# Taking the attention score products of an audio tower over 64 rows instead of 128

**Profile.** The page is one execution under the profiler, slowest core; times in us unless marked ns, Lnnn a source line. Parts: engine busy times, 40 slices in busy tenths (PEclk is TensorE's granted clock), DMA queues, the critical chain, the costliest instruction groups (busy, mean ns, idle before and its releaser), DMA issues.

```text
span 346.8 us, 5322 instructions; the slowest of 8 cores (342.2 to 346.8 us)
## 1 busy us (share of the span) xinstructions
PE 310.0 (89%) x1964; PEld 252.0 (73%) x1964; DVE 215.3 (62%) x637; ACT 185.5 (53%) x387; POOL 79.9 (23%) x106
## 2 busy tenths in 40 slices
PE   1858997978698998999999999999999999989992
PEld 1856976855476554779798997798975655889992
DVE  2157246576999875655424676889999735474322
ACT  0325542546737647664276753786676667474440
POOL 6447901104363004105000101151630000000000
PEclk9989999899969999999999999999999998999997
DMA  6970000000000000000000000000000000000001
GB/s 151 316 259 23 1 3 0 0 0 3 0 0 1 2 0 2 0 2 1 3 0 2 0 2 7 15 2 0 3 0 0 3 2 22 0 2 0 3 0 44
DMA packets 3330, 7.57 MB, mean 22 GB/s; under 512 B 428, under 2 KB 2408, under 8 KB 3048
## 3 DMA queue, kind: packets, MB, share of 16 engines
q1 hardware_dynamic: 3178, 7.17, 7.0%
q10 hardware_dynamic: 126, 0.06, 0.1%
HBM read 6.48 MB, written 0.75 MB: 21 GB/s over the span
## 4 chain that ended last, share of the span: by engine, by line
PE 59%; DVE 23%; ACT 8%; POOL 3%; DMA 2%; issue 2%; SPq 1%; DVEq 0%
PE PC L993 7%; DVE MX L1357 6%; PE P L906 5%; PE P L742 5%; PE P L890 4%; ACT ET L1112 3%; PE P L681 3%; PE P L867 3%; PE P L752 3%; PE P L993 3%; DVE KZ L1341 3%; PE P L682 3%; PE P L683 3%; PE P L708 3%; PE P L780 2%; DMA XX<-in_x 2%
## 5 line engine op out<-in xcount | busy, mean ns | idle before, releaser
L1357 DVE TENSOR_REDUCE MX<-P 124x1 f32<-124x367 f32 x96 | 44.4, 530 | 2.4 <-PE P L867 2.1
L1112 ACT ACTIVATE ET<-P 124x372 f32<-124x372 f32 (+1 forms) x96 | 39.8, 496 | 6.6 <-PE P L906 5.3
L993 PE MATMUL PC<-W,G 128*124 128x128 f32 x288 | 37.4, 273 | 0.3 <-ACT G L1141 0.3
L993 PEld LDWEIGHTS PC<-W,G 128*124 128x124 f32 x288 | 35.9, 186 | 2.0 <-ACT G L1141 1.1
L1141 ACT ACTIVATE G<-PC,C 128x372 f32<-128x372 f32 x48 | 26.9, 574 | 17.3 <-PE PC L683 17.1
L906 PE MATMUL P<-Q,KZ 128*124 128x372 f32 (+1 forms) x96 | 32.5, 394 | 2.4 <-DVE Q L1368 1.3
L867 PE MATMUL P<-KZ,Q 128*124 128x372 f32 x96 | 32.3, 406 | 0.1
L607 POOL TENSOR_TENSOR smA<-smA,POWER 124x3 f32<-124x3 f32 (+1 forms) x12 | 12.2, 1021 | 83.0 <-DVE smA L1264 59.5
L641 POOL TENSOR_TENSOR smB<-smB,POWER 124x3 f32<-124x3 f32 x8 | 7.2, 897 | 97.1 <-DVE smB L1173 97.1
L1446 DVE SCALAR_TENSOR_TENSOR HC<-PC,CB,HC 124x128 f32<-124x128 f32 x72 | 20.7, 344 | 12.1 <-PE PC L993 11.7
L906 PEld LDWEIGHTS P<-Q,KZ 128*124 128x124 f32 (+1 forms) x96 | 16.5, 183 | 15.9 <-ACT ET L1112 10.1
(11 more groups left out here) (208 smaller groups left out, 702.3 us busy)
## 6 DMA issues: line engine op xcount, KB each, us to landing
WS<-in_split_w SPq DMA_DIRECT2D x1, 1536.0 KB, 15.0
W<-in_weights SPq DMA_DIRECT2D x1, 1280.0 KB, 18.2
W<-in_weights SPq DMA_DIRECT2D x1, 896.0 KB, 10.8
XX<-in_x SPq DMA_DIRECT2D x8, 95.5 KB, 4.3
FW<-in_ffw SPq DMA_DIRECT2D x1, 514.5 KB, 11.7
WS<-in_split_w SPq DMA_DIRECT2D x1, 512.0 KB, 8.1
out<-HC SPq DMA_DIRECT2D x4, 124.0 KB
W<-in_weights SPq DMA_DIRECT2D x1, 448.0 KB, 5.6
```

Source lines behind the costliest of these rows:

```text
L993: mm = pe.matmul(tm((e + 1) % 2, k.PC)[:, c, :], chunk(k.G1[:, (2 * e + j) % 4, :], c), w("w2", 2 * e + j), start=(j == 0), stop=(j == 1))
L1112: s.activation(l.ET[0:rows, h % ET_HEADS, k, :], l.P[0:rows, st_bank(i), 0:NT], ACT.Exp, scale=FACTOR).then_inc(l.exp1.sem, 1)
L1357: v.tensor_reduce(l.MX[:, u // CH, u % CH:u % CH + 1], l.P[0:TP, (1 + u) % 3, 0:L], AX.X, ALU.max)\
```

**Old kernel.**

| what | before |
|---|---|
| measured time, median of 3 runs | 349.43 us (348.12 to 350.06) |
| the profiled execution's own time | 348.63 us |
| its span, slowest core (3) | 346.8 us |
| spans of the 8 cores | 342.2 to 346.8 us |
| TensorE busy | 310.0 us, 89% |
| VectorE busy | 215.3 us, 62% |
| ScalarE busy | 185.5 us, 53% |
| GpSimd busy | 79.9 us, 23% |

**Computes.**

```python
# x: (b, s, 128), 8 heads of c = 16 features
qkv = (x @ qkv_w.T + qkv_b).reshape(b, s, 8, 3, 16)
q, k, v = qkv[..., 0, :], qkv[..., 1, :], qkv[..., 2, :]
scores = einsum('bshc,bthc->bhst', q, k) / sqrt(16)
attn = softmax(scores, axis=-1)
ctx = einsum('bhst,bthc->bshc', attn, v).reshape(b, s, 128)
return ctx @ out_w.T + out_b
```

**Change tried.** Both score products read rows 0 to 63 for even heads and rows 64 to 127 for odd heads, of the stationary and of the moving operand alike. `KZ` keeps its shape, but its other 64 rows are neither cleared nor read, and the waits on `presets` count one step less. The order of all other work is unchanged.

```diff
+def half(h):
+    return slice(64 * (h % 2), 64 * (h % 2) + 64)
...
-            l.presets = sig("presets", 2)
+            l.presets = sig("presets", 1)
...
                     yield "b.presets"
-                    g.memset(l.KZ[:, :, :].bitcast(F32), 0.0).then_inc(l.presets.sem, 1)
                     g.memset(l.V[:, :, :, HD + 1:32], 0.0)
                     g.memset(l.V[:, :, :, HD:HD + 1], 1.0)
                     g.memset(l.M[:, :, :, :], 0.0).then_inc(l.presets.sem, 1)
...
-                            pe.wait_ge(l.presets.sem, 2)
+                            pe.wait_ge(l.presets.sem, 1)
...
-                        pe.matmul(l.P[0:TP, (1 + u) % 3, 0:NT], chunk(l.Q[:, h // 2, :], c), l.KZ[:, h, :],
+                        pe.matmul(l.P[0:TP, (1 + u) % 3, 0:NT], chunk(l.Q[half(h), h // 2, :], c), l.KZ[half(h), h, :],
                                   start=True, stop=True).then_inc(l.s1_mm.sem, 1)
...
-                        pe.matmul(l.P[0:keys(k), st_bank(i), 0:NT], chunk(l.KZ[:, h, :], k, keys(k)), l.Q2[:, h // 2, :],
+                        pe.matmul(l.P[0:keys(k), st_bank(i), 0:NT], chunk(l.KZ[half(h), h, :], k, keys(k)),
+                                  l.Q2[half(h), h // 2, :],
                                   start=True, stop=True).then_inc(l.st_mm.sem, 1)
...
-                    if p == 0:
-                        v.wait_ge(l.presets.sem, 1)
...
                 yield "b.maxT"
                 v.wait_ge(l.s1_max.sem, l.s1_max.through(n))
-                v.wait_ge(l.presets.sem, 2)
+                v.wait_ge(l.presets.sem, 1)
```

**Effect.** Change in run time: +5.8%.

The changed kernel takes 368.53 us (median of 4 runs, 367.53 to 372.42), against 348.89 us (348.12 to 350.06) for the kernel before beside it: a ratio of 1.058, 95% interval 1.050 to 1.066. It is slower by 19.6 us, outside the range that was given. Ratios here are worked out from fast runs alone, those in which no die of the chip lags, and can differ a little from the quotient of two medians. The profiled execution took 372.42 us, and the span of its slowest core (0) is 370.6 us.

What follows compares the result with a forecast made beforehand. It took as bounds a short early wait of TensorE, later TensorE's own order with the maxima and exponentials that free its banks. The sum was 349.4 - 1.3 - 0.8 = 347.3 us, range 343.5 to 352.5.

Steps and rivals of the forecast that it cites:

- the granted clock of TensorE: TensorE's clock over the whole kernel: the prediction does not mention it and gives it no term in the sum.
- the changes of form: TensorE emptying between 64-row and 128-row products, about 0.1 us at some 60 expert-stage borders: 6 us, 353 us; slower had chance 0.25.
- The clearing: Second lane's 2.58 us memset beside the normalisation: removal takes about 1.3 us off the path; first lane's worth nothing.
- Products no shorter, some side by side: Score products of 372 columns: none shorter, but neighbouring even and odd heads may run side by side, 0.8 us in all.

**Why the prediction was wrong.**

The prediction was 347.3 us, 2.1 us faster than before; the kernel became 19.6 us slower, 368.5 us against 348.9. The step that failed is that the sum took the granted clock of TensorE as the same before and after, a term of nothing without a reason. A second term, the changes of form, was left out of the sum though its price was known.

**The main cause is the clock of TensorE: with the 64-row score products it was at its low level, half of the full clock, for 67 us of a core's span instead of 20 us (means of eight cores).** The changes between 64-row and 128-row products cost time besides. (Products of 64 rows use half of TensorE's array; a change from them to products of 128 rows or back is called a change of form here.) The two traces can be matched product by product, 1,964 on each core, and the growth of the distances between them sorted by the clock (worked out from the records, means of eight cores):

```
                                                     growth
ahead of the first score product                    -1.5 us
behind it, full clock in both kernels               +4.0
behind it, full clock before and low clock after   +18.0
behind it, the rest                                 +0.5
```

The sum is 21.0 us, and the profiled execution is the slowest of the four. So some 18 of the 21 us fall where the changed kernel alone has the low clock, and 4 us are the changes of form at the full clock, less what products side by side give back. The 18 us hold changes of form too. How much they add there is not shown, but the rate gives no sign of much: over the whole kernel such stretches grew by 0.37 us for each us that they last (18.9 / 50.5), and in the kernel with 72 rows below, which has no change of form, by 0.36 (11.8 / 32.9).

Runs with one of the two costs each show that both exist. With only 72 rows read in every score product, a number at which the form doesn't change, the mean clock fell from 0.960 to 0.985 down to 0.922 to 0.946, and the kernel took 359.5 us, 10.5 us more. With all rows read except in the first product of each of the 42 runs of score products, the clock stayed at 0.966 to 0.985 and the kernel took 357.6 us, 8.7 us more. With nothing but the second lane's clearing moved to an idle time it took 0.9 us less by the ratio (0.2 us more to 1.9 us less), 347.5 us. The product of the three ratios, 1.031 x 1.027 x 0.9975 = 1.056, is near the measured 1.058, but that is partly luck: the changed kernel had the low clock for longer than the one with 72 rows (67 us against 46, means of eight cores), and at the full clock it lost only 4.0 us behind the first score product, where the kernel with 42 products of 64 rows lost 7.7.

**The clearing: right in kind, the size within the scatter.** The prediction read that GpSimd's memset held up a normalisation (4.41 us instead of 0.86), and priced its removal at the 1.3 us that TensorE stood idle, not at the memset's 2.58. The first score product comes 1.3 us earlier in TensorE's time (median of 8 cores), and TensorE has no idle time in front of the transposes of that normalisation any more. As a gain in the kernel's time it is not shown, as the interval of the ratio with the clearing moved reaches 1.0005. The Trainium skill, SBUF — State Buffer, Terms, says that VectorE and GpSimd share a pair of ports as an exclusive lock, so that the loser is blocked for the other's whole instruction; the trace agrees, as the normalisation still takes 2.08 us beside the 1.38 us memset of `M` that stayed.

**Products no shorter, some side by side: right in kind, and small.** A 64-row product lasts 0.33 us at the full clock, as a 128-row one does. At the full clock, 111 of 734 neighbouring score products on the eight cores now begin within 0.1 us of each other, and none of about 1,100 did before. A run of 21 score products with its neighbours became shorter, 5.53 us instead of 5.76 (median of the 6 cores with the full clock in both). But only the runs where lanes and heads alternate have such pairs. No run measured this gain by itself; it is contained in the 368.5 us.

**The changes of form: priced nearly right, and left out of the sum.** The prediction named the emptying of TensorE as the strongest way to the other side, at 0.1 us for each of some 60 borders, 6 us, and gave 353 us for it. The price holds: 8.7 us for 84 borders are 0.10 us each. Two things failed. The count was taken for the expert stage alone; TensorE's list has 42 runs of score products, hence 84 borders, and at the full clock a stretch across one run, two borders, grew by 0.20 us (median of 227). And this stood as a rival with a chance of a quarter instead of as a term of the sum, although the overlap of score and value products in the trace of before, about 0.07 us where 0.16 is usual, already showed that a change of form is not free. Even with all 84 borders in the sum it would have come to 347.3 + 8.4 = 355.7 us, 13 us short of the measured time. The Trainium skill, TensorEngine Tiling (Array Packing), Key Properties, says that a change of tiling mode, as against a change of tile, drains the engine. The traces agree: at 72 rows a 128-row product and the score product behind it keep their usual distance, 0.31 us at the low clock, and at 64 rows it is 0.45 us.

**The clock: missed altogether.** The prediction counted busy time of TensorE and took its clock as given. The low clock took 21 us of core 3 before and takes 62 us after. The products of 372 columns in it are spaced at 0.31 us instead of 0.17, the 128-row products of other stages among them, which the change never touched. That is why the extra time appears in the whole attention stage. In every kernel the clock falls near the first score products, soon after a wait of TensorE of about 2.3 us. What differs is how long it stays low: 3 to 10 us before, 7 to 14 us in the two kernels with changes of form but whole rows in most products, 10 to 14 us with 72 rows, and 17 to 21 us in the changed kernel (eight cores each). A second low stretch, some 20 us later, is there on all eight cores of the changed kernel and of the one with 72 rows, and on no core of the others. TensorE's busy share does not show it: in the stretch that went from 16.48 to 20.96 us the engine was busy for 93% before (15.32 / 16.48) and 94% after (19.62 / 20.96), at clocks of 0.79 and 0.59. The Trainium skill, TensorE: Matmul & The Clock Gate, Part 1, says that the chip sets this clock by how busy TensorE has recently been; here the clock fell though the time with a matmul in flight did not, and what the two kernels with the lower clock have in common is fewer rows in the score products.

In the run with 72 rows the odd heads also lost most of their data, so that run alone can't part rows from data. The changed kernel leaves out only rows that held zeros in `KZ`, and its clock fell further, so lost data are not needed for it. The 84 changes of form are not enough either: added to whole rows, or made by 42 products of 64 rows, they left the mean clock where it was.

What stays open is the exact share of each cost in the changed kernel, and why its clock fell lower (58 to 81 us at the low clock on the eight cores) than with 72 rows (38 to 56 us): it may come from the 8 rows less, or from fewer rows and changes of form together. No kernel had both costs except the changed one.

**What to carry to other kernels.**

Zero rows in a matmul are not waste to be removed for its own sake: at 372 columns a 64-row product took the 0.33 us of a 128-row one, so halving the rows gives nothing unless neighbours fall in different halves. Look at the granted clock of the stage first: if it is already low in part (0.79 in the first score stage before), rows taken away can cost far more than any product. And before using the 64-row form, count the places in TensorE's order where it meets 128-row products (0.1 us each here). The cheap part of such a change, here a memset that blocked VectorE, can be had alone by moving it to a time when GpSimd waits; here it was worth about 1 us, which the runs don't set apart from nothing.

**What the runs showed that was not expected.**

- With fewer rows in the products the granted clock was lower at the same busy time. With 72 instead of 128 rows in 192 of 1,964 recorded products the low clock grew from 10 to 28 us per core to 38 to 56 us, and the kernel's time by 3.1%.
- Three ratios of separate runs that multiply to the measured one don't prove their shares: sorted by the clock, the changed kernel's own trace gives the low clock about 18 of 21 us, where the separate runs gave the two costs 10.5 and 8.7 us.
- A product of 4 columns is not a cheap probe: 42 of them, with their weights, cost 15.1 us with their changes of form, where 84 changes of form without added products cost 8.7 us.
- Two score products in different halves of the array begin almost together, 0.01 us apart in this timeline of the kernel after (core 0), at the low clock:

```profile
123.70 0.67 PE L909 MATMUL P<-Q,KZ 64*124 64x372 f32 x1
123.71 0.98 PE L870 MATMUL P<-KZ,Q 64*124 64x372 f32 x2
```
